# Three weight blocks in quarter loads, and a new order of splits and of one key chunk at the start of a cross-attention kernel

## The edit

Three edits. The blocks V0, Q0 and K1 go into `PIECES`, so that each comes in four loads of 256 KB (rows of 2 KB on a partition instead of 8 KB), and ScalarE waits for each chunk by itself. On VectorE the low parts of V0's chunks 2 and 3 come ahead of `inverse_deviation(0)` and `normed(0)`, and that of K1's chunk 1 ahead of `queries_out`. On TensorE the passes of chunk 1 for head 0 of the next keys come behind the queries' turn.

```diff
-PIECES = [("B", 0), ("B", 1), ("B", 2), ("B", 3), ("LQ", 0), ("LO", 0)]
+PIECES = [("V", 0), ("Q", 0), ("K", 1),
+          ("B", 0), ("B", 1), ("B", 2), ("B", 3), ("LQ", 0), ("LO", 0)]
...
             queries(0)
-            keys(1, 0, range(0, 2))
+            keys(1, 0, range(0, 1))
             queries_turn(0, ("Q", 0, 0))
+            keys(1, 0, range(1, 2))
...
             row_stats(0, EPS0)
-            split_all(("V", 0), range(0, 2))
+            split_all(("V", 0))
             inverse_deviation(0)
             normed(0)
-            split_all(("V", 0), range(2, 4))
             dve.wait_ge(par_loaded, 16)
...
             value_lo(0, 2)
+            split_all(("K", 1), range(1, 2))
             queries_out(("Q", 0, 0))
-            split_all(("K", 1), range(1, 2))
             queries_lo(0)
             split_all(("K", 1), range(2, 4))
```

## What the kernel has to compute

```python
# per core: x 112x512, ctx 375x512; layer 0 twice (16 heads of 128, one extra bias key), then an MLP, then layer 1 (GQA)
h = layer_norm(x, ln1_scale, ln1_offset)
qh = h @ wq + bq;  kh = ctx @ wk + bk;  vh = ctx @ wv + bv       # 2048 columns each
kh, vh = concat(kh, bias_k), concat(vh, bias_v)                  # 376 keys
weights = softmax(qh @ kh.T / sqrt(128))
x = x + (weights @ vh) @ wo + bo                                 # twice, with own weights
x = x + gelu(layer_norm(x) @ w_fc1 + b_fc1) @ w_fc2 + b_fc2
x = layer_norm(x + attention_32_heads_of_16(x, ctx, mask) @ Wo + bo) * gamma + beta
```

## Baseline

| | |
|---|---|
| median of 3 runs | 328.12 us (327.76, 328.12, 363.03) |
| the profiled execution's own time | 327.89 us |
| its span on the slowest core (7) | 326.1 us |
| spans of cores 0 to 7 | 324.2, 324.3, 324.6, 325.7, 323.6, 324.6, 324.0, 326.1 us |
| mean granted clock of cores 0 to 7 | 0.994, 0.997, 0.997, 0.988, 0.994, 0.993, 0.996, 0.988 |
| busy on core 7: TensorE, VectorE, ScalarE, GpSimd | 305.7, 241.3, 214.1, 130.7 us |
| chain that ended last, by engine | TensorE 77%, VectorE 11%, DMA 4%, ScalarE 4%, issue 2% |

### Profiler output for the unedited kernel

One profiled execution on the slowest core, in us unless ns is written; L12 is line 12 of the kernel. 1 busy time (PEld: TensorE's weight loads), 2 busy tenths in 40 slices (PEclk: granted clock), 3 DMA queues, 4 the chain that ended last, 5 costly groups with the idle time before them and its releaser, 6 DMA issues.

```text
span 326.1 us, 5408 instructions; the slowest of 8 cores (323.6 to 326.1 us)
## 1 busy us (share of the span) xinstructions
PE 305.7 (94%) x1830; PEld 266.4 (82%) x1830; DVE 241.3 (74%) x528; ACT 214.1 (66%) x497; POOL 130.7 (40%) x145
## 2 busy tenths in 40 slices
PE   3988899999999999999999999999999999899981
PEld 3965898899889889879988998898898789876751
DVE  1575679768586876796877685868878699689955
ACT  3376578657467847556676574677777599479951
POOL 0238727167066226124441670662245830180000
PEclk9999799999999999999999999999999999999997
DMA  7995693463433471531634634335727477320001
GB/s 198 309 299 149 211 255 135 157 238 131 177 129 132 138 280 61 198 129 49 240 130 156 231 144 171 130 131 153 257 84 252 152 210 215 85 103 0 2 2 29
DMA packets 11723, 50.95 MB, mean 156 GB/s; under 512 B 1544, under 2 KB 2008, under 8 KB 6976
## 3 DMA queue, kind: packets, MB, share of 16 engines
q1 hardware_dynamic: 11312, 50.45, 46.9%
q10 hardware_dynamic: 128, 0.11, 0.1%
q0 software_dynamic: 256, 0.03, 0.1%
HBM read 50.33 MB, written 0.23 MB: 155 GB/s over the span
## 4 chain that ended last, share of the span: by engine, by line
PE 77%; DVE 11%; DMA 4%; ACT 4%; issue 2%; POOL 1%; SPq 1%; DVEq 0%; ACTq 0%; POOLq 0%
PE bank L856 44%; PE bank L891 11%; PE bank L895 5%; PE bank L953 4%; DMA w_raw<-in_w 4%; PE bank L1086 4%; PE bank L935 3%; DVE p_all L1734 2%; DVE w_split L1360 2%; ACT p_all L788 2%; PE bank L955 2%; PE bank L915 1%; POOL w_split L418 1%; DVE w_raw L1741 1%; PE bank L1190 1%
## 5 line engine op out<-in xcount | busy, mean ns | idle before, releaser
L418 POOL TENSOR_TENSOR w_split<-w_raw,w_split 128x512 fp32r<-128x512 f32 x68 | 88.7, 1332 | 41.9 <-ACT w_split L502 23.0
L502 ACT ACTIVATE w_split<-w_raw 128x512 fp32r<-128x512 f32 x164 | 90.8, 626 | 3.4 <-DMA w_raw<-in_w 3.2
L856 PE MATMUL bank<-ctx_s,w_split 128*128 128x376 f32 x384 | 74.7, 341 | 0.9 <-DVE w_split L1360 0.9
L856 PE MATMUL bank<-w_split,ctx_s 128*128 128x512 f32 (+1 forms) x288 | 71.4, 396 | 1.5 <-DVE w_split L1360 1.5
L1360 DVE TENSOR_TENSOR w_split<-w_raw,w_split 128x512 fp32r<-128x512 f32 x96 | 66.3, 732 | 2.2 <-ACT w_split L502 2.1
L856 PEld LDWEIGHTS bank<-ctx_s,w_split 128*128 128x128 f32 x384 | 66.2, 191 | 1.9 <-DVE w_split L1360 1.2
L856 PEld LDWEIGHTS bank<-w_split,ctx_s 128*128 128x128 f32 (+1 forms) x288 | 52.5, 186 | 13.7 <-DVE w_split L1360 2.2
L409 POOL DMA_DIRECT2D v_s<-vbias_s x8 | 4.6, 569 | 73.1 <-DVE v_s L1360 73.1
L523 ACT ACTIVATE p_all<-bank,nmax 112x376 f32<-112x376 f32 x32 | 18.2, 571 | 17.5 <-DVE nmax L1381 17.5
L891 PE MATMUL bank<-w_split,hb_s 128*112 128x512 f32 x96 | 27.5, 403 | 0.7 <-POOL w_split L418 0.6
L530 ACT ACTIVATE pT_s<-bank 128x336 fp32r<-128x336 f32 x32 | 14.4, 449 | 20.3 <-PE bank L935 20.3
(11 more groups left out here) (142 smaller groups left out, 517.3 us busy)
## 6 DMA issues: line engine op xcount, KB each, us to landing
w_raw<-in_w SPq DMA_DIRECT2D x36, 1024.0 KB, 5.4
w_raw<-in_w SPq DMA_DIRECT2D x24, 256.0 KB, 4.6
q_row<-in_qrow SPq DMA_DIRECT2D x9, 224.0 KB, 6.1
bo<-in_rows SPq DMA_DIRECT2D x1, 896.0 KB, 20.5
p_all<-in_first SPq DMA_DIRECT2D x2, 443.5 KB, 4.7
p_all<-in_first SPq DMA_DIRECT2D x1, 887.0 KB, 8.9
bo<-in_gb SPq DMA_DIRECT2D x1, 448.0 KB, 7.7
p_all<-in_pick SPq DMA_DIRECT2D x1, 264.0 KB, 7.8
```

The source lines that it names most:

```text
L418: pool.tensor_tensor(lo, full, f32(hi), ALU.subtract).then_inc(w_lo_pool, 1)
L502: act.activation(hi, full, ACT.Copy).then_inc(w_hi, 1)
L856: mm = pe.matmul(out, l(a), r(b), start=(i == 0 and k == 0), stop=(i == len(pairs) - 1 and k == len(PASSES) - 1))
```

## Measured

The kernel now needs 0.68% less time.

The kernel after takes 325.86 us (median of 6 runs) where the kernel before, on the same chip, takes 328.02 us; the ratio is 0.9932, 95% interval [0.9915, 0.9949]: 2.2 us less. (One run of 344.09 us, in which two cores had a mean granted clock of 0.91, is left out of the ratio.) The profiled execution took 325.53 us, with spans of 321.3 to 323.7 us over the cores; before they were 323.6 to 326.1 us.

A forecast was written before the change was run, and what follows sets the result against it. The prediction took TensorE to bound the first 35 us, with early gains kept. Value waits of 1.5 us and query waits of 1.4 us sum to 2.9 us: 328.1 - 2.9 = 325.2 us, range 323.4 to 327.4.

The forecast's parts named there:

- What bounds the start: First 35 us: everything waits for TensorE, then busy without a gap for over 100 us, so early gains should be kept.
- The query waits: TensorE at the queries: 0.87 us for the next keys' second chunk disappears, 1.29 us for qT_s is partly filled; 1.4 us.
- the 0.87 us wait: At the queries, TensorE waits for the next keys' second chunk because VectorE takes the queries first; moving the chunk removes it.
- The clock: Behind the queries on cores 3 and 7, clock about 0.73; fewer gaps may lift it, another 1.5 us, outside the sum.
- The value waits: TensorE at the values: quarter loads and splits no longer behind the norm remove both waits, 0.84 + 0.64 = 1.5 us.
- The 0.84 us: First value product waits for the value block, one 1024 KB load ScalarE rounds only from 15.80 us; quarters remove it.
- The 0.64 us: Inside the values, TensorE waits for chunk 2's low part, which VectorE does behind the norm's four steps; it goes.
- the norm could come later without harm: On VectorE the norm comes later, yet is needed only when the second value product is done.
- The other side: Quarter loads, 2 KB rows and twelve issues, bring queries' and next keys' blocks late; TensorE waits, clock falls longer: 329.5 us.

## Looking back

### Why the prediction came out right, though two of its terms were wrong

The main cause of the measured 2.2 us is the query part of the change, the next keys' second chunk behind the queries' turn, and it works twice. Run alone, without the quarter loads and the new place of the norm, it takes the kernel from 327.98 to 325.65 us, ratio 0.9925 [0.9912, 0.9938]; the whole change gives 0.9932 [0.9915, 0.9949].

- **What bounds the start, and that a gain is kept.** The prediction took TensorE for the bound, and said that what is won early stays because TensorE is busy without a gap behind it. That held where the clock is the same: from the first scores to the end a core takes 289.8 to 290.3 us in the profiles of every variant, however early it starts, if it is not one of those that fell to half clock. (Three cores of the 53 took 290.5 to 290.7 us, which was not followed up.)
- **The query waits, forecast at 1.4 us.** The mechanism was right: moving the next keys' second chunk behind the queries' turn removed the 0.87 us wait ahead of it, the wait for the queries' low part fell from 1.29 to 0.76 us (0.53 us of it filled, about 0.5 were forecast), and a new wait of 0.27 us came that the sum lacked, since the turn now catches up with VectorE's addition. Net 3.84 - 2.68 = 1.16 us from the end of the queries to the first scores, on all eight cores with the query part alone and on seven with the whole change (on core 6 it is 0.76 us).
- **The clock, left out of the sum as a mere chance.** This is the first step that failed. The prediction said that fewer gaps "may lift" the low clock for another 1.5 us. They do, and regularly. Before, TensorE idled for 2.16 us of the 3.84 us ahead of the scores, and on cores 3 and 7 of the profiled run the granted clock then fell to 0.50, half of full speed, for 3 us and more; such a core took 291.5 us from the first scores to the end instead of 290.0. Which cores it hits changes; in the profiles of the four variants that keep the old order of the queries it was 2, 1, 4 and 4 of the eight, and the slowest one counts. The runs without a profile say the same: in the core profiles a mean clock of 0.992 or less stands only on cores that fell, and of the runs behind the ratios whose clocks are on record, 68 of 72 with the old order have such a core, against 1 of 19 with shorter or filled gaps. Six passes whose product is thrown away, put into those gaps of the kernel before, left the start of the scores where it was and still made the kernel 1.0 us faster, 326.69 against 327.72 us, ratio 0.9966 [0.9953, 0.9979], with all eight cores at 289.9 to 290.0 us from the first scores to the end. So the clock is shown to be worth about 1.0 us, and with the 1.16 us of waits it makes up the 2.2 to 2.3 us of the query part.
- **The value waits, forecast at 0.84 + 0.64 = 1.5 us.** This is the second step that failed: quarter loads and value splits ahead of the norm, without the query part, gave 327.68 us, ratio 0.9999 [0.9984, 1.0013]. The 0.84 us was one core's own: on core 7 the first keys ended at 16.4 us and ScalarE had the value block only from 15.8 us, on five of the other seven the block was there in time, and the two left waited 0.3 and 0.4 us. The 0.64 us stood on every core and went, and with the whole change the turn of the normed input came 1.0 us earlier on average. But the small load of the value bias rows stands behind eight quarter loads in the one DMA queue; on some cores GpSimd had it only at 21 to 23 us (18.5 to 20.0 us before), and it started the queries' low parts that much later. Those cores took up to 8.9 us from the turn of the normed input to the end of the queries, which takes 7.0 us elsewhere. With the rows loaded first in the kernel after, and nothing else changed, all eight took 6.9 to 7.0 us, and the kernel 324.54 against 327.72 us, ratio 0.9903 [0.9889, 0.9917], where the query part alone had 0.9925 [0.9912, 0.9938]: loads and norm then pay some 0.7 us, about half of what was forecast, and only roughly known, as the two intervals overlap a little. The prediction also held that the norm could come later without harm. On some cores it could not: its turn on TensorE waited 1.09 us on core 2 of the kernel after, and 0.77 to 0.84 us on four cores with the norm moved alone, each time with one step of the norm stretched to 1.20 to 1.66 us beside an operation of GpSimd.
- **The other side.** The prediction feared that quarter loads would make the queries' and keys' blocks late. It was not those blocks but a 32 KB load behind them, and it ate the gain without turning it into a loss.

So the forecast of 325.2 us was close to 325.86 us because two errors cancelled: 1.5 us too much at the values, 1.0 us too little for the clock, with 0.2 us too much for the new wait. The time alone would have confirmed both terms; the parts run by themselves did not.

### What to carry to other kernels

Read a wait that is to be removed on all cores before it goes into the sum: one that only a single core shows is the spread of load times, and the slowest core decides. Where TensorE has two gaps close together and the clock behind them is low on any core, price the gaps at their length plus the half-clock stretch; and where small operands share a queue with large loads, look at who waits for them before the large loads are cut into pieces or moved.

### What the runs showed of the hardware that was not expected

- Gaps of at most 1.3 us, 2.16 us in all within 3.84 us, were followed on some cores by a stretch of more than 3 us at 0.50 of the clock, starting when TensorE was already at full work again (core 7 before: the first scores start at 34.64 us, the granted clock is 1.00 in the half microsecond up to 34.5 us, 0.84 in the next and 0.50 from 35.0 to 38.0 us); with the shorter gaps (1.0 to 1.4 us of idle time in the stretches read) no core showed it in 32 core profiles of four variants. One run of the kernel after that was not profiled (326.56 us) has a core with a mean clock of 0.991 and the longest span, 324.8 us; whether that is the same stretch is not known. It costs 1.2 to 1.6 us each time. "TensorE: Matmul & The Clock Gate" of the Trainium skill, in Part 1, says that the same kernel can show another number of slow matmuls in another run; that agrees with the cores here, which change from run to run of the kernel before (mean clock 0.988 on cores 3 and 7 in one, on cores 2, 3, 6 and 7 in another).
- A low part that takes VectorE 0.68 us alone took 3.63 us from 26.43 us on, while GpSimd ran four such subtractions back to back from 24.17 to 29.50 us (core 6 after, lines L1362 and L419 of its timeline); on the other seven cores, where GpSimd's work fell otherwise, it took 0.8 to 1.5 us. The norm's last step took 0.55 us in 59 of 64 core profiles and 1.42 to 1.66 us in the other five, each time beside GpSimd's first operation on the bias rows. The start decides which of the two is long: where the norm's step started 0.12 to 0.39 us ahead, on seven cores, it kept its 0.55 us and GpSimd's operation took 1.30 to 1.57 us instead of 1.28; where it started at most 0.10 us ahead, or behind, it was the one stretched. This was not tried by itself. "GPSIMD Engine Reference" of the Trainium skill, in its Specifications, says that GpSimd shares its interfaces to the on-chip memory with VectorE, and names VectorE's instructions with two inputs there among those that contend. The long instruction, whose two inputs lie there, agrees with it; that these interfaces are the cause is argued, not shown.
